# Graph attention layer: four blocks instead of three gather raw rows of x, row buffers in another order, one more block of lead for GpSimd in the first half

**Profiler page.** One profiled execution on the slowest core, in us unless ns is written; L12 is line 12 of the kernel. 1 busy time (PEld: TensorE's weight loads), 2 busy tenths in 40 slices (PEclk: granted clock), 3 DMA queues, 4 the chain that ended last, 5 costly groups with the idle time before them and its releaser, 6 DMA issues.

```text
span 2645.4 us, 48285 instructions
## 1 busy us (share of the span) xinstructions
PE 1494.9 (57%) x15213; PEld 1372.4 (52%) x15214; DVE 1472.5 (56%) x4992; ACT 1033.4 (39%) x3259; POOL 1496.5 (57%) x1579
## 2 busy tenths in 40 slices
PE   0124665666556565656656565565565666565655
PEld 0124555565556554656555555565564555554555
DVE  5434655565557555656555555565565555555554
ACT  3533443344434343434334334344343343343433
POOL 5465465645564555465555655556555656555552
PEclk9957777677677777777677776776777777767777
DMA  7522222222222222222222222222222222222220
GB/s 204 178 74 61 69 80 68 78 70 78 70 77 74 76 69 77 74 78 71 73 79 67 77 80 68 76 72 75 77 73 72 79 69 77 79 68 75 78 58 25
DMA packets 115841, 206.65 MB, mean 78 GB/s; under 512 B 31660, under 2 KB 75090, under 8 KB 114044
## 3 DMA queue, kind: packets, MB, share of 16 engines
q0 software_dynamic: 50192, 103.42, 15.1%
q1 hardware_dynamic: 64763, 97.27, 11.5%
q10 hardware_dynamic: 626, 2.84, 0.3%
HBM read 186.96 MB, written 16.44 MB: 77 GB/s over the span
## 4 chain that ended last, share of the span: by engine, by line
PE 30%; another core or an unknown queue 28%; issue 16%; ACT 10%; DVE 7%; POOL 3%; DMA 3%; ACTq 2%; SPq 1%; POOLq 1%; DVEq 0%
PE pU L1242 12%; PE pS L1249 5%; ACT OT L1088 4%; PE pT L1217 4%; PE pT L1206 3%; POOL X L595 2%; PE pG L1206 2%; PE pS L1206 2%; DVE Dm L893 2%; ACT X L1115 2%; ACTq L1097 1%; ACT ex L1107 1%; DMA X<-H_table,idx 1%; PE pBC L1200 1%
## 5 line engine op out<-in xcount | busy, mean ns | idle before, releaser
L595 POOL DMA_INDIRECT X<-H_table,idx x660 | 628.0, 952 | 469.3 <-issue 224.7
L1217 PE MATMUL pT<-identb,O 125*128 125x128 bf16 x1800 | 235.6, 264 | 794.3 <-ACT OT L1088 536.3
L1217 PEld LDWEIGHTS pT<-identb,O 125*128 125x128 bf16 x1800 | 143.7, 114 | 845.1 <-ACT OT L1088 563.8
L595 POOL DMA_INDIRECT E<-H_table,idx x437 | 415.5, 951 | 288.8 <-issue 116.4
L595 POOL DMA_INDIRECT Z<-H_table,idx x420 | 399.7, 952 | 303.5 <-issue 109.6
L1115 ACT ACTIVATE X<-OT,w 128x125 f32<-128x125 bf16 x1792 | 530.0, 386 | 35.8 <-DVE w L947 34.3
L1088 ACT ACTIVATE OT<-pT 128x512 bf16<-128x512 f32 (+1 forms) x500 | 276.2, 552 | 651.5 <-remote 393.1
L926 DVE RECIPROCAL V<-den 125x1 f32<-125x1 f32 x100 | 16.4, 164 | 717.2 <-ACT ex L1107 594.0
L1206 PE MATMUL pG<-G,O 125*128 125x128 bf16 x3600 | 310.9, 248 | 8.6 <-issue 8.6
L1206 PEld LDWEIGHTS pG<-G,O 125*128 125x128 bf16 x3600 | 269.8, 114 | 9.3 <-issue 9.0
L869 DVE TENSOR_REDUCE s<-X 128x8 f32<-128x1024 f32 x200 | 268.8, 1344 | 0.0
(11 more groups left out here) (195 smaller groups left out, 2442.9 us busy)
## 6 DMA issues: line engine op xcount, KB each, us to landing
rawi<-D_table SPq DMA_DIRECT2D x50, 576.0 KB
ewt<-D_table SPq DMA_DIRECT2D x50, 576.0 KB
X<-H_table,idx POOLq DMA_INDIRECT x660
E<-H_table,idx POOLq DMA_INDIRECT x437
Z<-H_table,idx POOLq DMA_INDIRECT x420
hb<-H_table SPq DMA_DIRECT2D x100, 62.5 KB
xb<-in_x SPq DMA_DIRECT2D x100, 62.5 KB
out<-ob SPq DMA_DIRECT2D x100, 62.5 KB
```

The lines of the kernel that those rows point to most:

```text
L595: return eng.indirect_dma_start(out=Et[q][:, t * 128:(t + 1) * 128], out_offset=None, in_=x if b < RAW else H, in_offset=bass.IndirectOffs ...
L1217: last = eng.matmul(pT[:, k * 128:(k + 1) * 128], lhsT=O[b % 3][0:NB, t * 128:(t + 1) * 128], rhs=identb[0:NB, :], start=True, stop=True)
```

**Old kernel.**

| quantity | value |
|---|---|
| time, median of 3 | 2647.91 us (2646.55 to 2655.27) |
| profiled execution, its own time | 2647.24 us |
| its span | 2645.4 us |
| mean granted TensorE clock, share of full speed | 0.741 |
| PE busy | 1494.9 us (57%) |
| VectorE (DVE) busy | 1472.5 us (56%) |
| ScalarE (ACT) busy | 1033.4 us (39%) |
| GpSimd (POOL) busy | 1496.5 us (57%) |
| chain that ended last | PE 30%, another core or an unknown queue 28%, issue 16%, ACT 10%, DVE 7% |

**Computes.**

```python
h = relu(layernorm(x))
Q, K  = h @ W_Q.T, h @ W_K.T
score = sum(Q[dst] * K[src]) / sqrt(128) * exp(-dt)
# per destination: the 16 best scores are kept
w     = exp(score - max_of_destination) where kept, else 0
alpha = w / sum_of_destination(w)
out   = x + relu(h @ W_self.T + segment_sum(alpha * (h[src] @ W_msg.T), dst))
```

**Modification.**

`RAW` becomes 4, so block 3 also gathers rows of x and has them normalised in its buffer. The second half of `Z` becomes buffer 3 instead of buffer 6, and the three buffers in `X` become 4 to 6 instead of 3 to 5; the clearing of their last tiles follows. The lead in `in_step` is 5 for blocks 0 to 9, then 4, 3, 2, 1 for ten blocks each, and 0 from block 50 on. On ScalarE, the normalising of raw rows moves behind the weighing of the block before; for block 3 it comes at the end of iteration 1.

```diff
--- before.py
+++ after.py
@@ -53,7 +53,7 @@
     CH = [16, 16, 16, 16, 16, 18]
     NCH = len(CH)
     C0 = [sum(CH[:c]) for c in range(NCH + 1)]
-    RAW = 3
+    RAW = 4
     NE = 7
     NI = 6
     LEAD = 5
@@ -134,8 +134,8 @@
         hT = [sb(f"hT{q}", [128, 128]) for q in range(5)]
         G3 = [sb(f"G3{q}", [128, 3, 128], bf16) for q in range(2)]
         Gr = sb("Gr", [128, 128])
-        Et = [sb(f"E{q}", [128, T * 128]) for q in range(2)] + [Z[:, 0:T * 128]] + [
-            X[:, a:a + T, :].rearrange("p t d -> p (t d)") for a in (26 - T, 26, 26 + T)] + [Z[:, T * 128:2 * T * 128]]
+        Et = [sb(f"E{q}", [128, T * 128]) for q in range(2)] + [Z[:, 0:T * 128], Z[:, T * 128:2 * T * 128]] + [
+            X[:, a:a + T, :].rearrange("p t d -> p (t d)") for a in (26 - T, 26, 26 + T)]
         P = X[:, 26 + 2 * T:26 + 3 * T, :].rearrange("p t d -> p (t d)")
         junk = X[:, 26 + 3 * T:26 + 4 * T, :].rearrange("p t d -> p (t d)")
         OT = [sb(f"OT{q}", [128, T, 128], bf16) for q in range(3)]
@@ -605,7 +605,7 @@
                 return eng.snap(r1 - r0, min_val=0, max_val=M)
 
             def in_step(b, t):
-                a = b - max(0, 4 - b // 10)
+                a = b - max(0, 5 - b // 10)
                 if t == 1:
                     PX.wait(eng, a - 1, "Gx4")
                 elif t < 6:
@@ -1042,7 +1042,7 @@
             apply(1)
             eng.wait_ge(s_mt, 112)
             VS.wait(eng, "cnt2")
-            clear((2, 6), "zero1")
+            clear((2, 3), "zero1")
             for c in range(3, NCH):
                 root(c)
                 apply(c - 1)
@@ -1052,7 +1052,7 @@
             AS.mark(eng.activation(WmT[:, :], pT[:, 0:128], ACT.Copy), "WmT")
             apply(NCH - 1)
             eng.wait_ge(s_ht, 16 * nht)
-            clear((3, 4, 5), "zero2")
+            clear((4, 5, 6), "zero2")
 
             def raw_root(b):
                 f = 1 if b else 0
@@ -1141,7 +1141,7 @@
                     turned_nodes(b + 1, 0)
                 if b + 2 < B:
                     split(b + 2)
-                if RAW <= b + 1 < B:
+                if 3 <= b + 1 < B:
                     share(b + 1)
                 if b + 1 < B:
                     turned_nodes(b + 1, 1)
@@ -1153,10 +1153,6 @@
                     turned_nodes(b + 1, 4)
                 if b + 2 < B:
                     split_rest(b + 2)
-                if b + 2 in range(2, RAW):
-                    raw_root(b + 2)
-                    raw_apply(b + 2)
-                    AS.wait(eng, f"raw{b + 2}")
                 if 0 <= c < B:
                     above(c)
                     VW.wait(eng, c, "w")
@@ -1165,6 +1161,10 @@
                 for g in range(4):
                     if 0 <= c < B and (c < B - 1 or g < 2):
                         shares_of(c, g)
+                if b + 2 in range(2, RAW):
+                    raw_root(b + 2)
+                    raw_apply(b + 2)
+                    AS.wait(eng, f"raw{b + 2}")
             walk, general = relay(eng, "ACT")
             walk(FLAGS)
             general()
```

**After the run.** Run time went up by 2.2%.

The changed kernel takes 2709.27 us (median of 8, 2703.28 to 2713.58) against 2649.37 us for the kernel before in the same runs (2645.32 to 2655.27): 1.0224 times as long, 95% interval 1.0211 to 1.0238, some 60 us. In later runs, beside other kernels, it took 1.0199 times as long (1.0164 to 1.0235).

What follows compares the result with a forecast made beforehand. No engine was taken to set the pace: a ring of waits between PE, ACT, DVE and landing rows bounds the loop at 24.8 us a block. Sum: 2648 - 12 + 4 - 2 = 2638 us, range 2617 to 2660 us.

Steps and rivals of the forecast that it cites:

- a better lead: Block loop: ten blocks of lead 0 get a lead, 10 x 1.25 us, about 12 us less.
- cost for the raw block: Normalising block 3 on ScalarE, with VectorE's statistics before it: 3 to 6 us on the path, summed as 4 us.
- an earlier start: GpSimd gathers raw rows in its 20.2 us idle before the first gather from H: at most 2 or 3 us gained.
- a lead of 5 in the first ten blocks is hardly different from 4: Blocks 0 to 9: GpSimd already waits for indices from VectorE by block 6, so the longer lead changes hardly anything.
- blocks with a lead run 5% faster than those without: Block loop: ACT's mean of 261 against 248 instructions per 200 us, estimated as some 24.0 against 25.3 us a block.
- normalising one more block costs 3 to 6 us on the path: ScalarE spends 6.65 us normalising block 2; for block 3 part falls into existing waits, leaving 3 to 6 us.
- gathering raw rows early brings 2 or 3 us: Start of GpSimd's gathers: block 3's raw rows use idle time before H, at most 2 or 3 us gained.
- the new order of the buffers is free: Buffers in Z and X: their new order costs nothing by itself.
- The way to the other side: Led pace comes from phase, so the shift gains nothing; unpaced start adds 5 us, normalising counts fully: about 2660 us; slower 0.19.
- a longer unpaced start: Part of the slower case, at the start of the loop: adds 5 us.

**Why the prediction was wrong.**

Forecast were 2638 us, 12 us from a better lead, 4 us of cost for the raw block and 2 us back from an earlier start. Measured were 60 us more than before.

**The main cause of the outcome** is that the lead of 5 took away GpSimd's pauses. With it, the waits that space out the gathers of blocks 5 to 9 are for steps already past when the indices arrive, so GpSimd sends 15 or 16 gathers back to back for about 20 us, and the TensorE signals for which ScalarE waits come only 1.5 to 3.1 us after the last. ScalarE waits 13.9, 15.7, 16.3, 14.8 and 14.7 us, once in each of five iterations, in which its longest wait was 7.8, 7.4, 7.7, 6.6 and 8.4 us before. That is 38 us more, of the 49 us that are lost by block 5. The lead alone, on the old kernel, takes 1.0204 times the time of the kernel before, where the whole change takes 1.0199 to 1.0224 times; with the lead of the first ten blocks alone put back to 4, 36 to 42 us of the loss go; the changed kernel without the new lead takes 0.9995 times; and the changed kernel with three pauses per block in blocks 5 to 9, in which GpSimd waits for nothing but its own last gather, is back at 1.0083. What is left of the loss there is a burst of 28 gathers right behind the pauses, beside which ScalarE waits 24.7 us; with the pauses kept up to block 11 a burst of 29 follows them, and the time is no better (1.0075).

- **That a lead of 5 in the first ten blocks is hardly different from 4, since the indices come too late for it.** This is the step that failed worst: it put at nothing what costs 36 to 42 us. The premise is right: GpSimd waits up to 18.94 us for indices. But from it I concluded on when the gathers start and not on how they stand to each other. A wait that the indices make superfluous is gone as a start condition and also as a pause inside the block, and the pauses were what the loop lived on. In the kernel before, the gathers of blocks 6 to 9 come in groups of 3 to 11, with a lead of 5 in groups of 15 or 16.
- **That blocks with a lead run 5% faster than those without, so that ten more of them give 12 us.** This step failed too. The mean hid an order. In the kernel before, a block takes 25.3 us between blocks 5 and 14, 23.7 between 14 and 24, 23.6 between 24 and 34, and 25.5 between 39 and 49, where the lead has fallen to 0. The shift gives the ten blocks from 39 on a lead of 1 and makes them 1.9 us each faster (23.6 us, 18.6 us in all), more than the 12 us of the forecast. But blocks 5 to 39 became slower by 24.8 us. With the lead capped at 4, and so without the change in the first ten blocks, the shift cost 12.4 us, and by its trace it was behind by 12.9 us at block 5 already, while GpSimd gathered block 10 in one group of 11 and one of 5 instead of three of 5 and 6. I had 253 instructions of ACT in a window of high lead and 269 in one of low lead before me and averaged them.
- **That normalising one more block costs 3 to 6 us on the path.** With what the earlier start brings, it costs nothing that can be measured: four raw blocks with the old lead take 0.9995 times the kernel before (0.9980 to 1.0011). ScalarE spends 6.65 us on it, and two loads of its function table of 1.28 us each stand beside that, but the time shows none of it; whether the earlier start or waits that were there anyway take it up was not separated.
- **That gathering raw rows early brings 2 or 3 us.** It is part of the same null result and can't be told apart from the cost. The idle 20.2 us ahead of the first gather from `H` did go down, to 14.5 us.
- **That the new order of the buffers is free.** Nothing speaks against it, but it was not tried by itself; it stands in the same 0.9995.
- **The way to the other side** that I named, a longer unpaced start at 5 us, had the right word and a seventh to an eighth of the size (36 to 42 us). The 5 us had no row behind it. The trace of the kernel before could have told: in iteration 0, where GpSimd sent 22 gathers back to back from 121.06 to 148.4 us, ScalarE waited 17.51 us, until 152.45.

**What is not settled.** Which part of the chip delays TensorE's signals while GpSimd issues gathers is not shown. Code fetches (transfers of instructions to the engines) are hardly it: the trace has one at 233.9 us, at the start of the burst from 233 to 253 us, and then none until after 260 us, and signals that come together within 0.2 us are no sign of work that lacked code. Nor is it VectorE's work: VectorE is idle from 238.7 to 258.2 us in that burst. The Trainium skill ("SBUF — State Buffer", section "Who interferes with whom") tells of the opposite direction, in which a VectorE operation keeps GpSimd from writing descriptors; inside these bursts GpSimd is not kept waiting, since its gathers stand 1.25 us apart throughout. Whether in iteration 0 the other transfers of the start matter too was not tried; the number of gathers does go with the wait there, 22 with 17.5 us in the kernel before and 31 with 30.0 us when the lead alone is changed. Why blocks 5 to 39 of the changed kernel lose 24.8 us more was read from the traces alone, and no run separates it.

**What to carry to other kernels.**

A wait that paces one engine has two effects, when a thing starts and that there is a gap; if you loosen it, ask which gaps vanish, also off the critical path. If an engine's signals come late in a profile and it issued the work long ago, look at what GpSimd issues back to back at that time, and try pauses that depend on nothing else. And before a mean of stretches is multiplied, split it by the very quantity that the change moves.

**What the runs showed of the hardware that was not expected.**

While GpSimd issues indirect gathers back to back (0.95 us each, 0.30 us apart), TensorE's signals arrive late. In the changed kernel's five bursts of 15 or 16 gathers, the signal that ScalarE needed came 3.0, 1.6, 3.1, 3.1 and 1.5 us after the end of the last gather (for example 255.86 against 252.8 us); in a second profile of the changed kernel it came 2.3, 3.1, 3.0 and 2.9 us after four of them, and 1.2 us before the end of the other. So a burst holds signals back and lets some through; after groups of 4 or 5 gathers the first held signal came 0.8 to 1.3 us after it. Beside a burst of 28 gathers one took 30 us, from 311.1 us, where its matmuls end in the timeline, to 340.75 us, 4.7 us after the burst. Signals of ScalarE and VectorE were not late. In a burst of 12 gathers from 389.0 to 403.6 us, TensorE's signal for a group of turned nodes came at 399.7 us, 8.2 us after its matmuls end in the timeline, and ScalarE's next one at 400.61 us, at the very end of its instruction. In the burst from 304.8 us, two signals of VectorE, at 312.95 and 313.15 us, came at the end of their instructions, while TensorE's for matmuls that end at 310.3 us came at 324.7. TensorE's are later the further into a burst they fall: in the burst of 12, the one that came after 4.3 us was 1.1 us late, the one after 8.6 us was 6.9 us late. So a burst does harm by its length: in the kernel before, ScalarE's waits of 5 to 8 us in the first iterations (5.15 to 8.44 us) lie beside groups of 9 to 11 gathers.
